# Two-layer adjacency tiles as seven half-size block products, and a second set of gate banks in the last sweep

**Profiler page.** One profiled execution on the slowest core, in us unless ns is written; L12 is line 12 of the kernel. 1 busy time (PEld: TensorE's weight loads), 2 busy tenths in 40 slices (PEclk: granted clock), 3 DMA queues, 4 the chain that ended last, 5 costly groups with the idle time before them and its releaser, 6 DMA issues.

```text
span 988.7 us, 9162 instructions
## 1 busy us (share of the span) xinstructions
PE 961.6 (97%) x3716; PEld 362.8 (37%) x3716; DVE 236.5 (24%) x412; ACT 99.0 (10%) x209; POOL 47.1 (5%) x90
## 2 busy tenths in 40 slices
PE   5899999999999999999999999999999999999996
PEld 1233333333333434343433434334344343443332
DVE  5311111110202030202103031030310303105876
ACT  3220101000101010101000010000100001003443
POOL 2200000000000000000000000000000000001100
PEclk9999999999999999999999999999999999999998
DMA  9999999999999999999999989989899898899891
GB/s 359 422 422 421 421 421 421 420 423 420 422 422 367 419 357 413 355 390 361 383 373 348 419 342 370 374 338 420 335 388 384 323 377 322 332 360 424 307 386 62
DMA packets 53609, 371.28 MB, mean 376 GB/s; under 512 B 5952, under 2 KB 8128, under 8 KB 8896
## 3 DMA queue, kind: packets, MB, share of 16 engines
q1 hardware_dynamic: 53568, 370.70, 93.7%
HBM read 368.58 MB, written 2.10 MB: 375 GB/s over the span
## 4 chain that ended last, share of the span: by engine, by line
PE 90%; DMA 7%; DVE 1%; issue 1%; ACT 0%; ACTq 0%
PE low L300 37%; PE late L277 24%; PE up L277 20%; DMA ring<-adj_tiles 7%; PE late L309 4%; PE rz_ps L331 3%; PE hn_ps L335 2%; PE in_ps L353 1%; DMA hs<-x_tok 0%; DVE n_gate L532 0%; DVE mix L590 0%; DVE n_gate L534 0%; DVE mix L540 0%; DVE mix L539 0%; ACT L449 0%
## 5 line engine op out<-in xcount | busy, mean ns | idle before, releaser
L300 PE MATMUL low<-ring,y 128*128 128x512 f32 x864 | 374.8, 594 | 0.0
L300 PEld LDWEIGHTS low<-ring,y 128*128 128x128 f32 x864 | 162.9, 190 | 211.6 <-issue 211.6
L277 PE MATMUL up<-ring,y 128*64 128x512 f32 x728 | 169.4, 603 | 15.5 <-DVE y L557 9.2
L277 PE MATMUL late<-ring,y 128*64 128x512 f32 x728 | 165.4, 596 | 0.0
L505 DVE TENSOR_TENSOR acc<-late,acc 128x512 f32<-128x512 f32 x136 | 94.0, 691 | 213.5 <-PE late L277 164.9
L511 DVE TENSOR_TENSOR acc<-low,acc 128x512 f32<-128x512 f32 x15 | 10.4, 692 | 380.9 <-PE low L300 380.9
L277 PEld LDWEIGHTS up<-ring,y 128*64 128x64 f32 x728 | 49.6, 137 | 112.0 <-issue 94.8
L277 PEld LDWEIGHTS late<-ring,y 128*64 128x64 f32 x728 | 49.9, 137 | 97.0 <-issue 97.0
L277 PE MATMUL up<-hold,y 128*64 128x512 f32 x360 | 81.2, 597 | 0.6 <-DMA hold<-adj_tiles 0.6
L277 PE MATMUL late<-hold,y 128*64 128x512 f32 x360 | 80.4, 593 | 0.0
L467 ACT ACTIVATE m_up<-up 64x512 f32<-64x512 f32 x16 | 9.4, 590 | 662.7 <-PE up L277 662.7
(11 more groups left out here) (50 smaller groups left out, 279.5 us busy)
## 6 DMA issues: line engine op xcount, KB each, us to landing
ring<-adj_tiles SPq DMA_DIRECT2D x302, 1024.0 KB, 9.4
hold<-adj_tiles SPq DMA_DIRECT2D x45, 1024.0 KB, 12.0
hold<-x_feat SPq DMA_DIRECT2D x2, 1024.0 KB, 10.8
out_feat<-hold SPq DMA_DIRECT2D x16, 128.0 KB, 5.4
hs<-x_tok SPq DMA_DIRECT2D x3, 384.0 KB, 14.6
cst<-consts SPq DMA_DIRECT2D x1, 518.0 KB, 7.2
hs<-x_tok SPq DMA_DIRECT2D x1, 512.0 KB, 12.1
hs<-x_tok SPq DMA_DIRECT2D x1, 256.0 KB, 6.2
```

The lines of the kernel that those rows point to most:

```text
L277: last = pe.matmul(acc[half, :], st[:, c, cols], tile[:, c, :], start=first and c < 2, stop=True, skip_group_check=True)
L300: last = pe.matmul(low[:, :], y[:, j, c, :], tile[:, c, :], start=opens and c == 0, stop=True, skip_group_check=True)
```

**Old kernel.**

| | us |
|---|---|
| three runs, median (lowest to highest) | 989.59 (989.44 to 989.91) |
| profiled execution, own time | 990.65 |
| profiled execution, span | 988.7 |
| TensorE busy | 961.6 (97%) |
| VectorE busy | 236.5 (24%) |
| ScalarE busy | 99.0 (10%) |
| GpSimd busy | 47.1 (5%) |
| adjacency and other transfers | 371.28 MB, 93.7% of the DMA engines' span |

**Computes.**

```python
def _ggc(x, adj, W, wih, whh, bih, bhh):
    m = adj @ (x @ W)
    gi = m @ wih.T + bih
    gh = x @ whh.T + bhh
    i_r, i_z, i_n = jnp.split(gi, 3, axis=-1)
    h_r, h_z, h_n = jnp.split(gh, 3, axis=-1)
    r = jax.nn.sigmoid(i_r + h_r)
    z = jax.nn.sigmoid(i_z + h_z)
    n = jnp.tanh(i_n + r * h_n)
    return (1.0 - z) * n + z * x

h0 = jnp.maximum(_layernorm(x, axis=-1), 0.0)
h1 = jax.nn.relu(_ggc(h0, adj, W1, wih1, whh1, bih1, bhh1))
return x + jax.nn.relu(_ggc(h1, adj, W2, wih2, whh2, bih2, bhh2))
```

**Patch.** Each "both" tile is split into quarters (contraction halves by column halves), and the 2 x 2 by 2 x 2 block product is made of seven block products of 64 stationary columns, 256 contraction rows and 256 moving columns, instead of eight. VectorE forms the sums of quarters (four operations of 128 x 512 elements for each tile, one of them in place in the ring slot), GpSimd the differences of the stationary blocks (four of 128 x 128). The results go to two banks, and are joined once a turn by VectorE and ScalarE. The ring has 7 slots. The memsets of all but five rows of `acc2` and the split memset of each turn are gone. In the last sweep the gates alternate between two sets of banks and lag the products of the rows by one or two rows, with another order of rows. The order of tiles in the turns is unchanged.

```diff
-    RING = 8
+    RING = 7
...
-    LAST = [(15, []), (6, [14]), (14, []), (7, [14]), (13, []), (8, [14]), (12, []), (9, [14]), (0, [14]), (10, [14]),
+    LAST = [(15, []), (6, [14]), (7, [14]), (14, []), (8, [14]), (9, [14]), (13, []), (0, [14]), (10, [14]), (12, []),
             (1, [14]), (11, [14]), (2, [14]), (3, [14]), (4, [14]), (5, [14])]
+
+    GATES_AFTER = [[]] * 2 + [[k] for k in range(NB - 5)] + [[NB - 5, NB - 4], [NB - 3], [NB - 2]]
+
+
+    CATS = 3
+
+    LEAD = 2
...
+        sums = sb("sums", [P, 2, 3, 2, HB])
+        terms = sb("terms", [P, 2, 4, 2, D])
+        joint = sb("joint", [P, HB])
+        shared = sb("shared", [P, HB])
+        left_m = sb("left_m", [P, BLK])
...
-        low = pb("low", [P, BLK])
+
+
+        low = [pb(f"low{k}", [P, BLK]) for k in range(2)]
         late = [pb(f"late{k}", [P, BLK]) for k in range(2)]
-        t_ps = in_ps[:, HB:BLK]
+
+        hr = [pb("hr_ps", [P, BLK]), up[0]]
+        iz = [pb("iz_ps", [P, BLK]), up[1]]
+        N_PART, S_PART = slice(0, HB), slice(HB, BLK)
+        t_ps = hr[0][:, S_PART]
...
+        def cat_freed(q):
+
+            return q - 1 if q < NB + 2 else NB if q == NB + 2 else q - CATS + 1
+
+
+        def quarters(tile):
+            return tile[:, 0:2, 0:HB], tile[:, 2:4, 0:HB], tile[:, 0:2, HB:BLK], tile[:, 2:4, HB:BLK]
...
+            def column_terms(t, j):
+
+                m = double_at[t, j]
+                t1, t2, t3, t4 = (terms[:, m % 2, k] for k in range(4))
+                b11, b12, b21, b22 = y[:, j, 0:2, Y2], y[:, j, 0:2, Y1], y[:, j, 2:4, Y2], y[:, j, 2:4, Y1]
+                pool.wait_ge(h1_kept, j + 1)
+                if m >= 2:
+                    pool.wait_ge(tile_done, number[(1,) + doubles[m - 2]])
+                at = count(pool.tensor_tensor(t1, b12, b11, ALU.subtract))
+                pool.tensor_tensor(t3, b22, b12, ALU.subtract)
+                pool.wait_ge(pool_step, at)
+                at = count(pool.tensor_tensor(t2, b22, t1, ALU.subtract))
+                pool.wait_ge(pool_step, at)
+                pool.tensor_tensor(t4, t2, b21, ALU.subtract).then_inc(terms_ready, 1)
+
+            def keep_state(t):
+                pool.wait_ge(mix_ready, t + 1)
+                pool.tensor_scalar(hs[:, t, :], mix[0], 0.0, None, ALU.max).then_inc(hs_kept, 1)
...
+                    keep_state(t - 1)
+                for kind, i, j in TURN[t]:
+                    if kind == "both":
+                        column_terms(i, j)
                 cat_state(t, t)
-                if t >= 1:
-                    pool.wait_ge(cat_m, t + 1)
-                    pool.wait_ge(hs_kept, t)
-                    pool.wait_ge(cat_lo, t + 1)
-                    pool.memset(acc2[HI, t, :], 0.0).then_inc(messages_split, 1)
-                pool.wait_ge(mix_ready, t + 1)
-                pool.wait_ge(messages_split, t)
-                pool.tensor_scalar(hs[:, t, :], mix[:, :], 0.0, None, ALU.max).then_inc(hs_kept, 1)
...
+                m = double_at[t, j]
                 if t >= 2 and opens:
                     pe.wait_ge(low_kept, t - 1)
-                tile = tile_of(1, t, j)
-                for c in range(C):
-                    last = pe.matmul(low[:, :], y[:, j, c, :], tile[:, c, :], start=opens and c == 0, stop=True,
-                                     skip_group_check=True)
+                a11, a12, s1, a22 = quarters(tile_of(1, t, j))
+                s3, s2, s4 = (sums[:, m % 2, k] for k in range(3))
+                t1, t2, t3, t4 = (terms[:, m % 2, k] for k in range(4))
+                b11, b21, b22 = y[:, j, 0:2, Y2], y[:, j, 2:4, Y2], y[:, j, 2:4, Y1]
+
+                def product(bank, half, part, st, moving, first=False):
+                    return pe.matmul(low[bank][half, part], st, moving, start=first, stop=True, skip_group_check=True)
+
+                for u in range(2):
+                    product(0, LO, N_PART, b11[:, u], a11[:, u], opens and u == 0)
+                    product(0, HI, N_PART, b21[:, u], a12[:, u], opens and u == 0)
+                pe.wait_ge(terms_ready, m + 1)
+                product(1, LO, S_PART, t4[:, 0], a22[:, 0], opens)
+                product(1, HI, S_PART, t4[:, 1], a22[:, 1], opens)
+                pe.wait_ge(s1_ready, m + 1)
+                for u in range(2):
+                    product(1, LO, N_PART, t1[:, u], s1[:, u])
+                    product(0, HI, S_PART, t3[:, u], s3[:, u])
+                pe.wait_ge(s4_ready, m + 1)
+                for u in range(2):
+                    product(0, LO, S_PART, t2[:, u], s2[:, u])
+                    last = product(1, HI, N_PART, b22[:, u], s4[:, u])
                 last.then_inc(tile_done, 1)
...
+            def move_joint(t):
+                act.wait_ge(tile_done, number[1, t, t - 1])
+                if t >= 2:
+                    act.wait_ge(low_kept, t - 1)
+                act.activation(joint[:, :], low[0][:, S_PART], ACT.Copy).then_inc(right_moved, 1)
+                act.wait_ge(shared_ready, t)
+                act.activation(shared[HI, :], shared[LO, :], ACT.Copy).then_inc(shared_moved, 1)
...
+            def block_sums(t, j):
+
+                m, n = double_at[t, j], passing[1, t, j]
+                a11, a12, a21, a22 = quarters(ring[:, n % RING])
+                s3, s2, s4 = (sums[:, m % 2, k] for k in range(3))
+                dve.wait_ge(ring_in[n % RING], 16 * (n // RING + 1))
+                if m >= 2:
+                    dve.wait_ge(tile_done, number[(1,) + doubles[m - 2]])
+                at = count(dve.tensor_tensor(s3, a11, a21, ALU.subtract))
+                dve.tensor_tensor(a21, a21, a22, ALU.add).then_inc(s1_ready, 1)
+                dve.wait_ge(dve_step, at)
+                step(dve.tensor_tensor(s2, a22, s3, ALU.subtract))
+                dve.tensor_tensor(s4, a12, s2, ALU.subtract).then_inc(s4_ready, 1)
+
+            def join_low(t):
+
+
+                fore = t in FORE_ROWS
+                part2 = acc2[:, t, :]
                 dve.wait_ge(tile_done, number[1, t, t - 1])
-                dve.wait_ge(zeroed, NB)
-                dve.wait_ge(late_added, fores_before(t))
-                dve.tensor_tensor(acc2[:, t, :], low[:, :], acc2[:, t, :], ALU.add).then_inc(low_kept, 1)
+                dve.wait_ge(right_moved, t)
+                step(dve.tensor_tensor(joint[LO, :], low[0][LO, N_PART], joint[LO, :], ALU.add))
+                dve.tensor_tensor(shared[LO, :], low[1][LO, N_PART], joint[LO, :], ALU.add).then_inc(shared_ready, 1)
+                if not fore:
+                    dve.tensor_tensor(part2[:, S_PART], joint[:, :], low[1][:, S_PART], ALU.subtract)
+                    dve.tensor_copy(part2[:, N_PART], low[0][:, N_PART])
+                dve.wait_ge(shared_moved, t)
+                dve.tensor_tensor(left_m[HI, N_PART], low[1][HI, N_PART], shared[HI, :], ALU.add)
+                ins = dve.tensor_tensor(left_m[HI, S_PART], joint[HI, :], shared[HI, :], ALU.add)
+                if not fore:
+                    ins.then_inc(low_kept, 1)
+                else:
+                    step(ins)
+                    dve.wait_ge(late_added, fores_before(t))
+                    step(dve.tensor_tensor(left_m[HI, :], left_m[HI, :], part2[HI, :], ALU.add))
+                    step(dve.tensor_tensor(joint[:, :], joint[:, :], low[1][:, S_PART], ALU.subtract))
+                    dve.tensor_tensor(part2[LO, S_PART], part2[LO, S_PART], joint[LO, :], ALU.add)
+                    dve.tensor_copy(part2[HI, S_PART], joint[HI, :])
+                    dve.tensor_copy(part2[HI, N_PART], low[0][HI, N_PART])
+                    dve.tensor_tensor(part2[LO, N_PART], low[0][LO, N_PART], part2[LO, N_PART], ALU.add)                        .then_inc(low_kept, 1)
...
+                    for kind2, i2, j2 in TURN[t][n + LEAD:n + LEAD + 1]:
+                        if kind2 == "both":
+                            block_sums(i2, j2)
...
+            for k, (row, before) in enumerate(LAST):
+                q, behind = NB + k, GATES_AFTER[k - 1] if k else []
+                add_late(row, before + [NB - 1])
+                for g in behind:
+                    blend(NB + g, LAST[g][0])
+                dve.wait_ge(n_done, cat_freed(q))
+                dve.wait_ge(up_moved, q + 1)
+                dve.tensor_tensor(cat_of(q)[HI, :], acc2[HI, row, :], m_up[HI, :], ALU.add).then_inc(cat_m, 1)
+                if k < NB - 1:
+                    for g in behind:
+                        second_layer_out(NB + g, LAST[g][0])
+                for g in GATES_AFTER[k]:
+                    candidate(1, NB + g)
+            second_layer_out(2 * NB - 3, LAST[NB - 3][0])
+            candidate(1, 2 * NB - 1)
+            for q in (2 * NB - 2, 2 * NB - 1):
+                blend(q, LAST[q - NB][0])
+                second_layer_out(q, LAST[q - NB][0])
```

(167 more changed lines are left out.)

43 lines of the change are left out of this document (24 added, 19 removed).

**Estimate beforehand.** TensorE was taken to bound the kernel, transfers close behind, with VectorE setting the rate after the prepared tiles. 989.6 - 25 (tiles) - 8 (prepared tiles) - 4 (sweep) + 4 (transfers, ring) = 957 us, 941 to 985 in 8 of 10.

**Effect.** Faster: a run takes 2.2% less time than it did.

| | before | after |
|---|---|---|
| median (lowest to highest), us | 989.58 (989.44 to 989.91) | 967.79 (967.18 to 969.2) |
| profiled execution, own time / span, us | 990.65 / 988.7 | 967.18 / 965.1 |
| "both" tiles, 15 runs, 108 tiles, us | 373.8 | 351.6 |
| last sweep, from the end of the last of these runs, us | 100.6 | 99.7 |

The ratio is 0.9781, 95% interval 0.9764 to 0.9798: 21.8 us or 2.2% faster. Between the two profiles 23.6 us went: 22.2 in the runs of "both" tiles (from a run's first matmul to the first one behind it), 0.9 in the sweep, 0.5 ahead of the first run. The stretches between the runs add up to 415.0 us in both.

The account below looks back on a forecast made before the run.

Parts of the forecast that it names:

- Seven products take 3.0 us a tile: TensorE, "both" tiles: 28 half-size instructions, 14 pairs at 0.214 us, about 3.0 us instead of 3.43; 46 us over 108 tiles.
- VectorE sets the rate once the prepared tiles are used up: "Both" tiles: VectorE's sums, beside GpSimd's operations, need 3.1 to 3.5 us a tile, a little more than TensorE's 3.0.
- I take 3.2 us: Time assumed per "both" tile, from VectorE's 3.1 to 3.5: 0.23 us less a tile, 25 us in all.
- The prepared tiles give back about 8 us: Start of each turn: two tiles prepared ahead escape VectorE's rate, gaining about 8 us over 15 turns.
- The second gate banks hide about 4 us in the sweep: Last sweep: a second set of gate banks hides its waits, gaining about 4 us.
- Transfers and the shorter ring take back 4 us: Early turns: transfers and the shorter ring cost some 4 us.
- The strongest way to the other side: "Both" tiles: sums at 0.93 us each, 3.7 us a tile, ending near 1003 us; slower by over 0.2% given 0.12.

**Why the prediction was right on the whole, and where it missed.**

Main cause: the seven half-size products make a two-layer tile 0.41 us shorter on TensorE (3.02 us instead of 3.43), but only for the 51 of 108 tiles that stand first in their turn's run. For the other 57 VectorE's sums and GpSimd's differences hold each other up, the tile takes 3.45 us and nothing is gained. So the runs of tiles gave 22.2 us: about 20 from the fast tiles and 3 at the edges of the 15 runs, less 1 for the slow tiles. The kernel gained 21.8 (967.79 us, where 957 in a range of 941 to 985 was predicted).

- *Seven products take 3.0 us a tile, read from the weight loads of the gate products.* Right: 3.02 us.
- *VectorE sets the rate once the prepared tiles are used up.* Right that work beside TensorE sets the rate: with GpSimd's differences left out the kernel took 941.0 us, with VectorE's sums left out 940.9, all 108 tiles at 3.02 us in both. Nearly 27 us were lost because the two work at once. With half of the differences left out it took 942.5 us. The forecast counted one side only: that GpSimd lengthens VectorE (0.69 to 0.94 us). GpSimd's differences double as well, from 0.46 to 0.90 us, and by the trace it is the last of them that TensorE waits for.
- *"I take 3.2 us"* for a tile: this size was the largest miss. It was taken low in a range of 3.1 to 3.5 that the prediction itself had worked out, and 3.45 was measured. So the 25 us put down to it for 108 tiles came to -2 (0.02 us longer each).
- *The prepared tiles give back about 8 us.* Mis-sized the other way. Two tiles are prepared ahead, but this lead shrinks only by the difference of the two paces, so three or four tiles of a run come at full speed: 51 tiles, 0.42 us under 3.45 each, are 21 us.
- *What the forecast left out:* the full-width products lost about 0.2 us at the edges of each run, which the half-width ones do not, 3 us for 15 runs. Of the 33 us forecast for the sum of this term and the two before it (25, 8 and nothing) 22 were measured. With 3.45 us in its own sum and the rest as it was, the forecast would have been about 984 us (an estimate), at the end of its range; that the time came nearer to 957 rests on the prepared tiles and the edges, both put too low, and is partly luck.
- *The second gate banks hide about 4 us in the sweep.* About right in size by the profile: with the former sweep put back (one set of banks, the former order and lag) the sweep took 103.1 us instead of 99.7. The kernel took 970.1 us, 2.3 more, with intervals that overlap. What was missed is that joining the seven products' two banks makes the gates of row 15 wait 2.1 us, where before there was no wait; net, the sweep is 0.9 us shorter.
- *Transfers and the shorter ring take back 4 us.* Wrong: about nothing. TensorE's waits for ring transfers went from 6.2 to 7.8 us, but the stretches between the runs still add up to 415.0 us, and with GpSimd's differences left out, at 941 us, the same ring of 7 costs 6.9 us of waits.
- *The strongest way to the other side, all four sums at 0.93 us, near 1003 us.* Its condition nearly came true for the tiles behind the first of a run (three sums at 0.94, one at 0.83), but it added the full durations to 3.7 us. Sums that need not wait for each other start about 0.08 us before the one ahead ends, and the tile stayed at 3.45.

What holds the two engines up is shown by one more run: with VectorE's second operand taken from an accumulator bank instead of SBUF, sums of the same size (0.68 to 0.69 us) run beside the same differences (0.46 us), all 108 tiles take 3.02 us, and the kernel 942.3 us. So the cause is that VectorE reads two operands from SBUF while GpSimd's differences, which read SBUF too, are at work. In step, a sum and a difference together take 0.865 us; sums by themselves start 0.61 us apart, so a difference costs one 0.25. The Trainium skill says of this, in "SBUF — State Buffer", section "Who interferes with whom", that a VectorE instruction with two SBUF inputs contends with a GpSimd instruction that reads SBUF, since its second input comes through the read interface that they share, and that one with at most one SBUF input, outside its 2-port modes, does not. The runs agree on both sides. The same page of the Trainium skill, in "Summary: rules for kernel authors", has the second of two such instructions blocked until the first finishes. Here the measurement differs: a difference of 0.46 us adds only 0.25 us to a sum.

Open: whether a pause between VectorE's sums or another order of the two queues would give part of the 27 us back, and how many tiles prepared ahead would be enough, was not tried. Nor was a kernel without the join at the start of the sweep.

**What to carry to other kernels.**

Before giving side work to two engines, check what their operands are: VectorE operations with two SBUF inputs beside GpSimd operations that read SBUF cost both engines time: four of each took 3.45 us a tile here, where the four sums alone need 2.6 us (four times 0.61 us and some 0.1 us for each wait on a result) and the four differences alone 1.8. With one of VectorE's operands in an accumulator bank nothing was lost. Price a backlog by how fast it is eaten: two tiles prepared ahead, and a feeder that is 0.43 us slower than the consumer, gave three to four tiles at full speed in each run. When the chain of waits names an engine, look at how long its operations are without the neighbour before calling it slow.

**What the runs showed of the hardware.**

- Pairs of 64-column, 256-element fp32 products with other weights each time keep the pace of wider ones: 14 pairs of instructions in 3.02 us, 0.216 us a pair, at a granted clock of 1.00 (2.4 GHz).
- The full-width products of before cost about 0.2 us at the edges of a run besides 0.429 us for each instruction (8 in 3.63 us, 80 in 34.53 us); the half-width runs, with GpSimd's differences left out, have no such edge (3.02, 6.04 and 12.09 us for 1, 2 and 4 tiles).
- A VectorE sum of two SBUF operands and a GpSimd difference lengthen each other, and unequally: the sum from 0.69 to 0.94 us, the difference from 0.46 to 0.90 us. With one of VectorE's operands in an accumulator bank both keep their short times (0.68 and 0.46 us).
